# Attention half of a four-layer graph network: 1024-wide maxima, three query buffers, one block of sums and counts for two key tiles, keys interleaved with the first maxima

## The chip, the cores and the metric

The kernel runs on one core of one Trainium2 chip. The metric is device microseconds of one execution. Five engines work side by side, each through its own list of instructions in order: TensorE (PE; its weight loads are shown as PEld), VectorE (DVE), ScalarE (ACT), GpSimd (POOL) and SyncE (SP), which issues the loads and stores. They wait for one another through semaphores.

## The reference

Four layers follow one another on a graph of 4096 nodes with 128 features; after each the result is added to its input and normalised. The first three multiply features by the 4096 x 4096 matrix `adj` or its transpose (message passing, a gated unit, a degree-normalised convolution). The change concerns the fourth, attention of 4 heads of 32 with `adj` as its mask:

```python
q = (x @ Wq + bq).reshape(n, H, C)
k = (x @ Wk + bk).reshape(n, H, C)
v = (x @ Wv + bv).reshape(n, H, C)
attn = jnp.einsum('nhc,mhc->hnm', q, k) / np.float32(np.sqrt(C))
mask = adj == 0.0
neg = jnp.where(mask[None], -jnp.inf, attn)
m = jnp.max(neg, axis=-1, keepdims=True)
e = jnp.where(mask[None], 0.0, jnp.exp(neg - m))
alpha = e / jnp.sum(e, axis=-1, keepdims=True)
out = jnp.einsum('hnm,mhc->hnc', alpha, v)
x_r = x @ Ws + bs
beta = jax.nn.sigmoid(jnp.concatenate([out, x_r, out - x_r], axis=-1) @ Wb)
return beta * x_r + (1.0 - beta) * out
```

## The kernel before, in words

The first half of the program (to 1694 us) does the three propagating layers and is not touched. The second half works in 8 chunks of 512 queries (`CHUNK`, `NC`). Everything that follows is about it.

**Opening.** `keys(c)` (lines 971 to 987 on PE) turns the features of chunk c, multiplies them by the key weights for each head (L981) and by the value weights (L985); ScalarE and VectorE split each key into a rounded and a remaining part (L895, L1131). When all 8 chunks have their keys, the maxima of chunk 0 are found with nothing else beside them (`sides(prep, -1, 0, 0)`).

**Two passes over the scores.** The exponential needs each query's largest score first. So while chunk c is weighed, the maxima of chunk c+1 are prepared as "side" items:

- a side score (L1010) multiplies 128 queries of one head by 512 keys into one of four PSUM banks (4 to 7) that are used in turn; VectorE adds the mask of those queries and takes the maximum in one step (L1170, followed by a short read-out of 128x1);
- the query mask (`mask_q`, L1148) is made by VectorE from a load of 128x1024 of `adj`;
- when a query tile of 128 has all its maxima, five short VectorE steps (`row_maxima`, L1204 to L1209) split its maximum into a rounded and a remaining part in `spread`, TensorE turns them (L1015), and VectorE writes them as rows 96 and 97 of the queries `QA` (L1181);
- features, queries and residual of chunk c+1 are further side items (`x`, `query`, `xr`), the gate and the final turning of chunk c-1 too (`logit`, `turn`).

At the end of a chunk ScalarE copies all of `QA` to `QB` (L929), the queries that are weighed next.

**Weighing.** The loop is over 32 key tiles of 128. For each of the 4 heads `score` puts the key mask (L1043) and keys times `QB` (L1045) into one of two PSUM banks; ScalarE writes the exponential to `E` (L949). `sum_values` (L1054) multiplies a tile's exponentials by the values, one tile late. POOL adds the exponentials of two tiles (L880), and `count_pair` (L1065) sums the pair for the denominator. `mask_t` (L1143), 128x1024 for two key tiles, is made by VectorE.

**Finishing.** `divide` (L1224 to L1229), `mix` (L1233 to L1236) and `finish_norm` of chunk c-1 stand in VectorE's list at fixed tiles of chunk c.

The order on every engine is written out by hand: `side_order` hands side items to tiles (5 side scores a tile until the 128 of a chunk are used up), and `body` on each engine follows it. Chunks 1 to 6 are a hardware loop on PE, ACT and SP.

```python
for u, (h, kc) in enumerate((h, kc) for h in range(HEADS) for kc in range(KC)):
    rest.append(("score", t, h, kc))
...
count = (4 if t % 2 == 0 else 6) - busy.get(t, 0)
order[t] += rest[:count]
...
def side_bank(c, j):
    first = {0: PREP, NC: FINISH}.get(c, 0) if isinstance(c, int) else 0
    return bank(SIDE_BANKS + (first + j) % SIDES)
```

## Time and profile before

| what | value |
|---|---|
| median of 3 runs | 3215.24 us (3215.11 to 3224.3) |
| the profiled execution, its span | 3220.3 us (the profile states no other time of it) |
| mean granted TensorE clock | 0.960 |
| busy: PE, DVE, ACT, POOL | 93%, 82%, 54%, 46% |
| first half, unchanged code | to 1694.2 us |
| keys and values | 1694.2 to 1757.0 us |
| maxima of chunk 0 alone | 1757.0 to 1858.9 us |
| chunks 0 to 6, with maxima of the next | 1858.9 to 3070.7 us |
| chunk 7, without | 3070.7 to 3191.5 us |
| last counts, gate, norm, store | 3191.5 to 3220.3 us |

Times inside the profile are counted from the start of the span. PE's busy share says little here, since a matmul's length overlaps the next one; the distance from start to start is what it costs. A row of the timeline shows one group of like instructions: its start, its length, engine, line, operation, what it writes and reads, how many, and in brackets how long the engine sat idle before it and what released it. L numbers are lines of the kernel before.

### The profile page before, as it was taken

To read this page: it belongs to the slowest core of one execution; us is meant where nothing else is said; L and a number is where in the kernel's file an instruction comes from. 1 tells how busy PE (TensorE), PEld (TensorE's weight loads), DVE (VectorE), ACT (ScalarE), POOL (GpSimd) and SP (SyncE) were. 2 spreads that over 40 slices of the span, in tenths; PEclk is the share of its full clock that TensorE was granted. 3 is DMA by queue.
4 is the path that set the end of the run, shared out by engine and by line. 5 is a ranking of instruction groups with operands and counts; after the bars stand their busy time and mean duration, and the time that the engine had idled before them with its cause. 6 is when DMAs were issued, how large, how long until landed. Compare 5 with 4: busy or idle time off the path is not lost. (4 is left out here: it accounts for less than half of the span.)

```text
span 3220.3 us, 41843 instructions
## 1 busy us (share of the span) xinstructions
PE 2998.1 (93%) x13536; PEld 1826.0 (57%) x13536; DVE 2646.0 (82%) x3764; ACT 1740.7 (54%) x1877; POOL 1488.8 (46%) x823
## 2 busy tenths in 40 slices
PE   7999999999999999899997899998989998999997
PEld 6788887878777767678774433333333333333332
DVE  6888887888888867888888989897979797988931
ACT  5666666666666566566653044544444444444454
POOL 4555554455543434355432044454445444444454
PEclk9999999999999999999998599999999999999998
DMA  9999998999988867699971233332323232242211
GB/s 362 354 345 350 340 335 316 339 353 332 341 312 314 288 243 285 213 345 354 331 278 49 95 111 99 100 108 86 111 82 109 86 108 93 79 131 83 82 56 43
DMA packets 134504, 679.71 MB, mean 211 GB/s; under 512 B 13088, under 2 KB 18592, under 8 KB 68768
## 3 DMA queue, kind: packets, MB, share of 16 engines
q1 hardware_dynamic: 132640, 675.33, 58.9%
q8 instruction: 125, 2.05, 0.3%
q10 hardware_dynamic: 1664, 1.72, 0.2%
q14 instruction: 75, 0.61, 0.1%
HBM read 674.90 MB, written 2.10 MB: 210 GB/s over the span
## 5 line engine op out<-in xcount | busy, mean ns | idle before, releaser
L550 DVE TENSOR_TENSOR adj_lo<-raw,adj_hi 128x2048 fp32r<-128x2048 f32 x512 | 1197.9, 2360 | 248.0 <-ACT adj_hi L370 239.4
L370 ACT ACTIVATE adj_hi<-raw 128x2048 fp32r<-128x2048 f32 x512 | 977.8, 1916 | 486.5 <-DMA raw<-adj_t_dram 318.8
L880 POOL TENSOR_TENSOR E<-E 128x1024 f32<-128x1024 f32 x256 | 632.0, 2489 | 802.0 <-PE psum L1054 802.0
L949 ACT ACTIVATE E<-psum 128x512 f32<-128x512 f32 x1024 | 579.9, 596 | 665.0 <-PE psum L1045 651.0
L1170 DVE CUSTOM_DVE_ANT_0 masked<-psum,mask_q 128x512 bf16<-128x512 f32 x1024 | 648.9, 685 | 48.6 <-PE psum L1010 43.5
L450 PE MATMUL psum<-adj_hi,x_hi 128*128 128x512 f32 x2048 | 587.0, 409 | 41.3 <-POOL x_lo L333 20.6
L1045 PE MATMUL psum<-QB,K 98*128 98x512 f32 x1024 | 572.8, 593 | 0.0
L457 PE MATMUL psum<-adj_lo,x_hi 128*128 128x512 f32 x2048 | 555.5, 393 | 15.5 <-DVE adj_lo L550 15.0
L453 PE MATMUL psum<-adj_hi,x_lo 128*128 128x512 f32 x2048 | 558.4, 395 | 4.2 <-issue 4.2
L1010 PE MATMUL psum<-K,QA 96*128 96x512 f32 x1024 | 442.6, 484 | 46.4 <-DVE maxima L1170 34.6
L450 PEld LDWEIGHTS psum<-adj_hi,x_hi 128*128 128x128 f32 x2048 | 385.4, 191 | 151.5 <-issue 39.1
L457 PEld LDWEIGHTS psum<-adj_lo,x_hi 128*128 128x128 f32 x2048 | 385.4, 189 | 109.3 <-DVE adj_lo L550 29.2
L453 PEld LDWEIGHTS psum<-adj_hi,x_lo 128*128 128x128 f32 x2048 | 391.8, 191 | 89.0 <-issue 4.7
L1043 PE MATMUL psum<-mask_t,ident_b 128*128 128x512 bf16 x1024 | 406.1, 397 | 9.9 <-ACT E L949 9.7
L1010 PEld LDWEIGHTS psum<-K,QA 96*128 96x128 f32 x1024 | 200.6, 201 | 357.8 <-DVE maxima L1170 253.0
L331 POOL CAST x_hi<-U 128x256 fp32r<-128x256 f32 x128 | 166.0, 1297 | 362.4 <-PE psum L457 360.9
L1054 PE MATMUL psum<-E,values 128*32 128x512 f32 x2048 | 284.6, 629 | 0.0
L1043 PEld LDWEIGHTS psum<-mask_t,ident_b 128*128 128x128 bf16 x1024 | 100.6, 98 | 314.8 <-issue 174.5
L331 POOL CAST x_hi<-V 128x256 fp32r<-128x256 f32 x96 | 141.2, 1470 | 271.5 <-PE psum L457 271.2
L1143 DVE TENSOR_SCALAR mask_t<-raw_t 128x1024 bf16<-128x1024 f32 x128 | 181.4, 1418 | 103.2 <-PE psum L1045 97.2
L333 POOL TENSOR_TENSOR x_lo<-U,x_hi 128x256 fp32r<-128x256 f32 x128 | 212.6, 1661 | 18.9 <-POOL x_hi L331 0.4
L1045 PEld LDWEIGHTS psum<-QB,K 98*128 98x128 f32 x1024 | 209.8, 205 | 11.5 <-issue 11.0
(141 smaller groups left out, 2019.6 us busy)
## 6 DMA issues: line engine op xcount, KB each, us to landing
raw<-adj_t_dram SPq DMA_DIRECT2D x448, 1024.0 KB, 7.0
raw<-adj_dram SPq DMA_DIRECT2D x64, 1024.0 KB, 7.1
raw_q<-adj_dram SPq DMA_DIRECT2D x128, 512.0 KB, 3.6
raw_t<-adj_t_dram SPq DMA_DIRECT2D x128, 512.0 KB, 4.2
out_dram<-y SPq DMA_DIRECT2D x8, 256.0 KB, 2.5
w_sb<-weights_dram ACTq DMA_DIRECT2D x1, 960.0 KB, 8.9
X<-x_dram SPq DMA_DIRECT2D x1, 256.0 KB, 3.2
rows<-bias_rows_dram ACTq DMA_DIRECT2D x3, 64.0 KB, 11.3
```

The costliest lines, as they stand in the source:

```text
L331: pool.tensor_copy(x_hi[:, slots, :], source[:, n:n + 2, :]).then_inc(stage_hi, 1)
L370: act.activation(adj_hi[:, slot, :], raw[:, slot, :], ACT.Copy, **sums)\
L450: nc.tensor.matmul(accumulator(hs, b), x_hi[:, slot, :], adj_hi[:, slot, b * BANK:(b + 1) * BANK], start=first, stop=False)
L453: nc.tensor.matmul(accumulator(hs, b), x_lo[:, slot, :], adj_hi[:, slot, b * BANK:(b + 1) * BANK], start=False, stop=False)
L457: mm = nc.tensor.matmul(accumulator(hs, b), x_hi[:, slot, :], adj_lo[:, slot, b * BANK:(b + 1) * BANK], start=False, stop=final)
L550: nc.vector.tensor_tensor(adj_lo[:, slot, :], raw[:, slot, :], adj_hi[:, slot, :].bitcast(F32), ALU.subtract)\
L880: pool.tensor_tensor(E[:, q % 2, part_], E[:, q % 2, part_], E[:, 2, part_], ALU.add)\
L949: act.activation(E[:, exp_slot(t), h * CHUNK:(h + 1) * CHUNK], bank(h % 2), ACT.Exp)\
L1010: mm = nc.tensor.matmul(dst, QA[0:96, h, t * P:(t + 1) * P], K[0:96, h, kc * CHUNK:(kc + 1) * CHUNK], start=True, stop=True)
L1043: nc.tensor.matmul(bank(h % 2), ident_b[:, :], mask_t[:, (t // 2) % 2, t % 2, :], start=True, stop=False)
L1045: nc.tensor.matmul(bank(h % 2), K[0:98, h, t * P:(t + 1) * P], QB[0:98, h, :], start=False, stop=True).then_inc(scores_done, 1)
L1170: nc.vector.tensor_tensor_reduce(out=masked[:, j % 4, :], in0=src, in1=mask_q[:, t % 2, kc * CHUNK:(kc + 1) * CHUNK], scale=1.0, scalar=-3e38,
```

## The change

All of it is in the second half; the first half is the same code.

- A side score is 1024 keys wide: two products of 512 into two neighbouring banks, read by VectorE in one step. The four side banks are thus two slots (`SIDE_RING = 2`). A group is 4 heads of one query tile and one 1024-wide stretch; each pair of key tiles carries one group, 4 side scores, one after score 1 and one after score 2 of each tile. The maxima run two groups ahead (`LEAD = 2`).
- Queries lie in `Q[:, 3, ...]`, a ring of three chunks. The copy to `QB` is gone, and features, queries and residual are prepared two chunks ahead.
- The maximum is one row instead of two (`spread` is 97 wide), made by one negated reduction. ScalarE copies it, the turned features, the residual and the gate; VectorE did.
- `iteration(c, q)` on PE does two key tiles: their 8 scores with 4 side scores, then further side items (`extras`), then the sums of both tiles and the count of the pair before in one block.
- POOL makes `mask_t`, and the first 18 query masks; VectorE makes the other query masks, one in each pair, right behind the first wide reading. `mask_q` is a ring of four.
- The opening writes keys, values, the queries and residuals of chunks 0 and 1, and the maxima of chunk 0 into one list (`opening`): keys of later chunks stand between the maxima over earlier ones. Keys go through a ring of three banks.
- No hardware loops in this half: all 8 chunks are written out on every engine.

The diff, cut to its core:

```diff
+WIDE = 2 * BANK
+WIDES = N // WIDE
+MASKS = 4
...
-        QA = sb("QA", [P, HEADS, CHUNK], F32R)
-        QB = sb("QB", [P, HEADS, CHUNK], F32R)
+        Q = sb("Q", [P, 3, HEADS, CHUNK], F32R)
...
-        mask_q = sb("mask_q", [P, 2, N], BF16)
-        masked = sb("masked", [P, 4, CHUNK], BF16)
+        mask_q = sb("mask_q", [P, MASKS, WIDE], BF16)
+        masked = sb("masked", [P, 2, WIDE], BF16)
...
-        OUT_BANK, DEN_BANK = 2, 3
-        SIDE_BANKS, SIDES = 4, 4
+        KEY_BANK, KEY_RING = 1, 3
+        OUT_BANK, DEN_BANK = 2, 3
+        SIDE_BANK, SIDE_RING = 4, 2
+        GROUPS = NC * QT * WIDES
+        LEAD = 2
+        POOL_MASKS = QT * WIDES + LEAD
+        DIVIDE_AT, MIX_AT, NORM_AT, STORE_AT = 2, 8, 14, 15
...
+        def extras(c, q):
+            found = []
+            if c + 1 < NC and q in (2, 6, 10, 14):
+                found.append(("maximum", c + 1, (2, 6, 10, 14).index(q)))
+            if c + 2 < NC:
+                if q == 3:
+                    found.append(("x", c + 2))
+                if q in (4, 5, 8, 9):
+                    found.append(("query", c + 2, (4, 5, 8, 9).index(q)))
+                if q == 12:
+                    found.append(("xr", c + 2))
+            if c > 0 and q == 7:
+                found.append(("logit", c - 1))
+            if c > 0 and q == 11:
+                found.append(("turn", c - 1))
+            return found
...
+        def opening():
+            order = [("keys_x", 0)] + key_steps(0) + key_steps(1)
+            for k2 in range(WIDES):
+                rest = key_steps(2 * k2 + 2) + key_steps(2 * k2 + 3) if k2 + 1 < WIDES else []
+                count = len(rest)
+                for u in range(QT * HEADS):
+                    order.append(("score", QT * k2 + u // HEADS, u % HEADS))
+                    order += rest[u * count // 16:(u + 1) * count // 16]
...
@@ gpsimd
+                for c in range(NC):
+                    for q in range(PAIRS):
+                        if c + q > 0:
+                            add_pair(PAIRS * c + q - 1)
+                            make_mask_t(PAIRS * c + q + 1)
...
@@ tensor
+                def side(item):
+                    kind, n, dst = item[0], SIDE_NUMBER[item], side_slot(item)
+                    if n >= SIDE_RING:
+                        side_was_read(pe, SIDES[n - SIDE_RING])
...
+                def iteration(c, q):
+                    items = score_items(PAIRS * (c + 1) + q + LEAD)
+                    for half in range(2):
+                        t = 2 * q + half
+                        score(c, t, 0)
+                        score(c, t, 1)
+                        if items:
+                            side(items[2 * half])
+                        score(c, t, 2)
+                        if items:
+                            side(items[2 * half + 1])
+                        score(c, t, 3)
+                    for item in extras(c, q):
+                        side(item)
+                    sum_values(c, 2 * q)
+                    sum_values(c, 2 * q + 1)
+                    if c + q > 0:
+                        count_pair(PAIRS * c + q - 1)
...
@@ vector, in side() for a score
+                        nc.vector.tensor_tensor_reduce(
+                            out=masked[:, SIDE_NUMBER[item] % 2, :], in0=side_slot(item),
+                            in1=mask_q[:, g % MASKS, :], scale=1.0, scalar=-BIG / 10,
+                            op0=ALU.add, op1=ALU.max, accum_out=maxima[:, t, h, k2:k2 + 1])\
+                            .then_inc(side_read_dve, 1)
+                        if h == 0:
+                            make_mask_q(g + 1)
...
@@ vector
+                def iteration(c, q):
+                    items = score_items(PAIRS * (c + 1) + q + LEAD)
+                    for item in items[0:2]:
+                        side(item)
+                    if c > 0:
+                        if DIVIDE_AT <= q < DIVIDE_AT + QT:
+                            divide(c - 1, q - DIVIDE_AT)
+                        if q == MIX_AT:
+                            mix(c - 1)
+                        if q == NORM_AT:
+                            finish_norm(c - 1)
+                    for item in items[2:4]:
+                        side(item)
+                    for item in extras(c, q):
+                        side(item)
```

How the lists of three engines read in the middle of a chunk, before and now (L numbers of the changed kernel are its own).

TensorE before, a stretch of a chunk with its side scores (L1010), the block of sums (L1054), the block of counts (L1065) and a turned maximum (L1015), each block by itself:

```order
L1043 MATMUL psum<-mask_t,ident_b 128x512
L1045 MATMUL psum<-QB,K 128x512
L1010 MATMUL psum<-K,QA 128x512
L1043 MATMUL psum<-mask_t,ident_b 128x512
L1045 MATMUL psum<-QB,K 128x512
L1054 MATMUL psum<-E,values 32x512 x4
L1010 MATMUL psum<-K,QA 128x512 x2
L1065 MATMUL psum<-E,ones 32x512 x4
L1015 MATMUL psum<-ident,spread 98x128 x4
L1043 MATMUL psum<-mask_t,ident_b 128x512
L1045 MATMUL psum<-QB,K 128x512
```

TensorE now, from the last wide side score of a pair (L1074, two products) over the extra (L1082) and the block (L1128, L1140) to the next pair:

```order
L1074 MATMUL psum<-K,Q 128x512 x2
L1117 MATMUL psum<-mask_t,ident_b 128x512
L1119 MATMUL psum<-Q,K 128x512
L1082 MATMUL psum<-ident,spread 97x128 x4
L1128 MATMUL psum<-E,values 32x512 x8
L1140 MATMUL psum<-E,ones 32x512 x4
L1117 MATMUL psum<-mask_t,ident_b 128x512
L1119 MATMUL psum<-Q,K 128x512
L1117 MATMUL psum<-mask_t,ident_b 128x512
L1119 MATMUL psum<-Q,K 128x512
L1074 MATMUL psum<-K,Q 128x512 x2
L1117 MATMUL psum<-mask_t,ident_b 128x512
```

The sums of two tiles and the counts now stand together, behind the extra, and a side score is always two products into one slot.

VectorE before, in the same kind of stretch, readings of one product each (L1170) with a query mask (L1148) and a key mask (L1143) between them:

```order
L1170 ISA masked,maxima<-psum,mask_q 128x512
L1170 ISA maxima 128x1
L1148 TENSOR_SCALAR mask_q<-raw_q 128x1024
L1170 ISA masked,maxima<-psum,mask_q 128x512
L1170 ISA maxima 128x1
L1170 ISA masked,maxima<-psum,mask_q 128x512
L1170 ISA maxima 128x1
L1170 ISA masked,maxima<-psum,mask_q 128x512
L1170 ISA maxima 128x1
L1143 TENSOR_SCALAR mask_t<-raw_t 128x1024
```

VectorE now, the four wide readings (L1233) of one pair of key tiles and the query mask (L1221):

```order
L1233 ISA masked,maxima<-psum,mask_q 128x1024
L1233 ISA maxima 128x1
L1221 TENSOR_SCALAR mask_q<-raw_q 128x1024
L1233 ISA masked,maxima<-psum,mask_q 128x1024
L1233 ISA maxima 128x1
L1233 ISA masked,maxima<-psum,mask_q 128x1024
L1233 ISA maxima 128x1
L1233 ISA masked,maxima<-psum,mask_q 128x1024
L1233 ISA maxima 128x1
```

Four wide readings stand in place of eight to ten narrow ones, the query mask always follows the first of them, and the key mask has left VectorE.

POOL before, in the chunks (L880 adds the halves of a pair, L851 stages features, L131 is a norm's power):

```order
L880 TENSOR_TENSOR E<-E 128x1024 x14
L131 TENSOR_TENSOR norm_rstd<-norm_ve,minus_half 128x4
L880 TENSOR_TENSOR E<-E 128x1024 x18
L851 COPY xc<-V 128x512
L880 TENSOR_TENSOR E<-E 128x1024 x14
```

POOL now:

```order
L903 TENSOR_TENSOR E<-E 128x1024 x2
L886 TENSOR_SCALAR mask_t<-raw_t 128x1024
L903 TENSOR_TENSOR E<-E 128x1024 x2
L886 TENSOR_SCALAR mask_t<-raw_t 128x1024
L122 TENSOR_TENSOR norm_rstd<-norm_ve,minus_half 128x4
```

Behind the two additions of every pair now stands a key mask.

## Rows read from the trace of the kernel before

**Rows 1.** Windows: stretch, us, busy of five engines, granted clock, DMA share, GB/s

```profile
1694.20:1757.00 62.80, 49.07 (x172) 24.54 (x172) 53.93 (x105) 29.34 (x44) 24.05 (x21) 0.92 0.16 51
1757.00:1858.90 101.90, 86.16 (x152) 40.46 (x153) 97.30 (x301) 1.91 (x1) 0.00 (x0) 0.52 0.28 89
1858.90:3070.70 1211.80, 1127.11 (x5621) 447.97 (x5620) 1051.14 (x2390) 551.26 (x955) 561.31 (x235) 0.97 0.30 98
3070.70:3191.50 120.80, 113.86 (x640) 36.86 (x640) 27.61 (x42) 71.68 (x132) 76.23 (x34) 1.00 0.19 58
```

**Rows 2.** Timeline, TensorE, one key tile in the middle of chunk 3

```profile
2507.73 0.39 PE L1043 MATMUL psum<-mask_t,ident_b 128*128 128x512 bf16 x1
...
2508.20 0.39 PE L1043 MATMUL psum<-mask_t,ident_b 128*128 128x512 bf16 x1
...
2508.67 0.63 PE L1010 MATMUL psum<-K,QA 96*128 96x512 f32 x2
...
2509.14 0.39 PE L1043 MATMUL psum<-mask_t,ident_b 128*128 128x512 bf16 x1
...
2509.85 0.39 PE L1043 MATMUL psum<-mask_t,ident_b 128*128 128x512 bf16 x1
...
2510.41 1.06 PE L1054 MATMUL psum<-E,values 128*32 128x512 f32 x8
```

**Rows 3.** Timeline of the last chunk: scores, exponential, sums, counts, POOL

```profile
3172.77 0.39 PE L1043 MATMUL psum<-mask_t,ident_b 128*128 128x512 bf16 x1
...
3173.42 1.08 ACT L949 ACTIVATE E<-psum 128x512 f32<-128x512 f32 x2 [0.95 <-PE psum L1045]
...
3174.08 0.39 PE L1043 MATMUL psum<-mask_t,ident_b 128*128 128x512 bf16 x1 [0.22 <-ACT E L949]
...
3175.11 1.07 PE L1054 MATMUL psum<-E,values 128*32 128x512 f32 x8
...
3175.99 1.04 PE L1065 MATMUL psum<-E,ones 128*32 128x512 f32 x8
...
3176.36 4.71 POOL L880 TENSOR_TENSOR E<-E 128x1024 f32<-128x1024 f32 x2 [2.84 <-PE psum L1054]
...
3176.97 0.39 PE L1043 MATMUL psum<-mask_t,ident_b 128*128 128x512 bf16 x1
```

**Rows 4.** Timeline of chunk 3: a side product, its reading, and what follows

```profile
2501.04 0.69 DVE L1170 CUSTOM_DVE_ANT_0 masked<-psum,mask_q 128x512 bf16<-128x512 f32 x1
...
2501.79 0.19 PEld L1010 LDWEIGHTS psum<-K,QA 96*128 96x128 f32 x1 [0.38 <-DVE maxima L1170]
...
2513.07 0.49 PE L1010 MATMUL psum<-K,QA 96*128 96x512 f32 x1
...
2513.60 0.69 DVE L1170 CUSTOM_DVE_ANT_0 masked<-psum,mask_q 128x512 bf16<-128x512 f32 x1 [0.34 <-PE psum L1010]
```

**Rows 5.** Timeline: masks on VectorE that start while POOL adds

```profile
2217.60 5.16 POOL L880 TENSOR_TENSOR E<-E 128x1024 f32<-128x1024 f32 x2 [3.34 <-PE psum L1054]
...
2219.28 1.24 DVE L1143 TENSOR_SCALAR mask_t<-raw_t 128x1024 bf16<-128x1024 f32 x1
...
2511.65 4.71 POOL L880 TENSOR_TENSOR E<-E 128x1024 f32<-128x1024 f32 x2 [5.48 <-PE psum L1054]
...
2514.21 2.70 DVE L1148 TENSOR_SCALAR mask_q<-raw_q 128x1024 bf16<-128x1024 f32 x1
```

**Rows 6.** A query product in the timeline, then groups (L1148 of 1693 to 1855 us)

```profile
2200.58 1.02 PE L1005 MATMUL psum<-xt,wq_sb 128*96 128x512 f32 x2
...
2201.44 0.38 PE L1043 MATMUL psum<-mask_t,ident_b 128*128 128x512 bf16 x1
...
L1148 DVE TENSOR_SCALAR mask_q<-raw_q 128x1024 bf16<-128x1024 f32 x20 | 17.0, 851 | 0.0
...
L1226 DVE RECIPROCAL denom<-denom 128x128 f32<-128x128 f32 x32 | 30.3, 946 | 0.4
...
L851 POOL COPY xc<-V 128x512 f32<-128x512 f32 x16 | 9.8, 611 | 21.4 <-issue 11.3 <-PE psum L1001 6.6 <-PE psum L976 3.2
```

More of the change, by code:

```diff
@@ new lines, in key_steps @@
+        def key_steps(kc):
+            steps = [("key", kc, h) for h in range(HEADS)] + [("value", kc)]
+            if kc + 1 < KC:
+                steps.insert(1, ("keys_x", kc + 1))
+            if kc < 2:
+                steps += [("first_query", kc, h) for h in range(HEADS)] + [("first_xr", kc)]
+            return steps
+        def opening():
[6 more added lines that the diff above has]
+                    order += rest[u * count // 16:(u + 1) * count // 16]
+                    if k2 == WIDES - 1 and u % HEADS == HEADS - 1 and u > HEADS:
+                        order.append(("maximum", 0, u // HEADS - 1))
+            for g in range(LEAD):
+                order += score_items(QT * WIDES + g)
+                if g == 0:
+                    order.append(("maximum", 0, QT - 1))
+            return order
@@ new lines, in side_items @@
+        def side_items():
+            items = [item for item in opening() if item[0] in ("score", "maximum")]
+            for c in range(NC):
+                for q in range(PAIRS):
+                    items += score_items(PAIRS * (c + 1) + q + LEAD) + extras(c, q)
+            return items + [("logit", NC - 1), ("turn", NC - 1)]
+        RING_KEYS = [item for item in opening()
+                     if item[0] in ("key", "value", "first_query", "first_xr")]
+        SIDES = side_items()
+        KEY_NUMBER = {item: n for n, item in enumerate(RING_KEYS)}
@@ new lines, in graph_kernel, with counts @@
+        SIDE_NUMBER = {item: n for n, item in enumerate(SIDES)}
+        def counts(items, kinds):
+            mine = [item for item in items if item[0] in kinds]
+            return {item: n + 1 for n, item in enumerate(mine)}
+        KEY_HI = counts(RING_KEYS, ("key", "first_query"))
+        KEY_ACT = counts(RING_KEYS, ("first_xr",))
+        KEY_DVE = counts(RING_KEYS, ("key", "value", "first_query"))
+        SIDE_HI = counts(SIDES, ("query",))
+        SIDE_ACT = counts(SIDES, ("maximum", "x", "xr", "logit"))
```

709 lines of the change are left out of this document (335 added, 374 removed).

## The prediction

> **What bounds the kernel now.** I read the windows first, then the order of time inside a pair of key tiles, then single groups. In the windows [rows 1] the attention half has four parts: keys and values (62.8 us), the first chunk's maxima alone (101.9 us), the seven chunks that carry the next chunk's maxima (1211.8 us, 173.1 us each, 10.8 us for a pair of key tiles), and the last chunk, which carries none (120.8 us, 7.55 us a pair). Everything ahead of 1694.2 us is the same code before and after, and counts zero. In the first two parts VectorE is busy for 53.93 of 62.8 and 97.30 of 101.9 us: it bounds the opening. In the chunks TensorE is the one that is never far from full.
>
> TensorE's own needs there come from the starts, not from the lengths, which overlap. In the tile that starts at 2507.73 [rows 2] one score (mask product and key product) follows the other by 0.47 us; two products for the maxima take 0.47, so 0.235 each; the value block starts 0.56 behind the last score. In the last chunk [rows 3] a block of sums or counts followed by another takes 0.88, the last one 0.98 until the next score starts. The exponential starts 0.65 behind its score, and the score that reuses its bank 0.65 behind the exponential (3172.77, 3173.42, 3174.08). POOL's addition starts 1.25 behind the value block (3175.11, 3176.36) and takes 4.71 for both halves. VectorE reads a maximum product 0.53 behind its start, the next step follows 0.61 later [rows 4], and TensorE goes on 0.75 behind the start of that reading (2501.04, 2501.79).
>
> **The pair of key tiles, worked out for the change.** Let the first score of a pair start at 0. The order is: scores 0 and 0.47; wide product 0.94; score 1.41 (its bank is free at 1.30); wide product 1.88; score 2.35; then the second tile: score 2.82; the next waits for the exponential of the score at 2.35, so 3.65 instead of 3.29; wide product 4.12; score 4.59; wide product 5.06; score 5.53. Sums start 0.56 later, and 0.88, 0.88 and 0.98 bring the next pair to 8.83 us. That is TensorE's path with nobody late. One block of three in place of three blocks saves about 0.5 us in a pair (two entries of 0.09 to 0.2 and two exits of 0.1), and the last chunk pays for it: without wide products its eight scores wait on exponentials, 1.30 for every two, and the same sum gives 7.75 in place of 7.55.
>
> Now VectorE. A wide reading has 512 columns more. I take 0.61 + 0.53 = 1.14 us for it (the 0.53 is 512 columns at the rate that leaves 0.08 of the 0.61 fixed); the upper end is twice 0.61, 1.22. The first wide product is read at 0.94 + 0.235 + 0.53 = 1.71, so the query mask is tried at 2.85. POOL's two additions of the pair before run from -0.61 to 4.10 (the last value block starts 1.86 ahead of 0). **This is the step that decides.** In [rows 5] a mask step on VectorE that starts during POOL's addition lasts until 0.55 behind the end of POOL's running step: the one at 2514.21 took 2.70 us and ended at 2516.91, POOL at 2516.36; the one at 2219.28 ended at 2220.52, when POOL's first half was over. At 2.85 the second half is running, so the mask ends near 4.65, the second wide reading starts at about 4.6 and frees its slot 0.75 + 0.53 = 1.28 later, at 5.9. The wide ring has two slots: the fourth wide product of the pair needs that slot and was to start at 5.06. It starts at 5.9, all behind it moves by 0.86, and a pair takes **9.69 us**. Queued behind that product on TensorE stand the last score and the whole block.
>
> Extras stand between the last score and the block, and each needs the third wide reading (over at about 7.03, TensorE is there at 6.86: 0.17, or 2.1 us for 12 in a chunk). Their own time: seven full-precision products (four queries, one residual, two for the gate) at 0.86 [rows 6] make 6.0, and six sets of transposes, one pass of 512 columns instead of two, 0.43 each, make 2.6. The finishing of the chunk before lies on VectorE between the second and third reading, in four pairs that all have an extra and in two others: four reciprocals of 0.95 [rows 6], five steps on 512 columns that I bound by the same 0.95, and the last norm; about 9 us a chunk, and in this place each of it holds TensorE. A chunk then takes 16 x 9.69 + 8.6 + 2.1 + 9.0 = 174.7 us, against 173.1 now. What the merged block gives is spent on the ring.
>
> All chunks: chunk 0 has no finishing, 163.4; five times 174.7 is 873.5; chunk 6 runs its last two pairs without products and has fewer extras, 157.9; chunk 7 is 16 x 7.75 plus 2.2, 126.2. Together 1321.0, up to POOL's last addition 1320.4. Now this stretch is 1858.9 to 3191.5, 1332.6 us: **12 us less**. The 28.8 us behind it are the same steps in another order: zero. The copy of the queries at each chunk's start is in the 173.1 that I compare with.
>
> POOL gets the key mask (128x1024, one input). No such step of POOL is in the trace. From below: twice a copy of 128x512 at 0.61, 1.2 us; from above: one addition with two inputs, 2.36. I take 1.3, nearest to the copy. POOL is then busy 4.71 + 0.55 + 1.3 = 6.6 of 9.69 us, at the upper end 7.7: no cost. The mask for pair p+1 is ready near 6 and needed at 9.69. Loads stand two pairs ahead on SP's queue, each behind the mask that frees its buffer: hidden. ScalarE takes over the maximum and residual copies, some ten steps a chunk, in a stretch where it is busy 551 of 1212 us: hidden.
>
> **The opening.** VectorE's work there is 53.93 + 97.30 = 151.2 us. The 20 query masks go to POOL: -17.0 [rows 6]. The 128 narrow readings (78.1) become 64 wide ones (73.0): -5.1. The two groups that run ahead add eight readings, 9.1. Steps below 3 us that come and go about cancel. That makes 138.2, and the two stretches together leave VectorE 13.5 us idle now; with keys spread among the readings I keep half of it, 6.8: 145 in place of 164.7, **20 us less**. Keys cost TensorE 0.86 each, and POOL's 18 masks at 1.3 to 2.4 plus memsets end long before VectorE does. Bounds: 11 us if the idle time stays, 26 us if it goes.
>
> **The sum.** -12 - 20 = -32 us. The profiled execution spans 3220.3 us, 5 above the median of the runs, 3215.2, and inside their range; I carry the difference over: **3183 us**, with its own range 3150 to 3215 (the opening's bounds and about 0.25 us a pair).
>
> **Rivals.**
> A, faster: the mask slips in and the ring costs nothing. Then 0.86 us for each of 110 pairs, 95 us, comes off: 3088. For it: VectorE needs the mask only a pair later, and a mask that is tried before 1.75 waits for the first addition alone. Against it: 2.85 lies 1.1 us inside the second addition. The page SBUF — State Buffer of the Trainium skill, section "Who interferes with whom", says that whichever of the two issues first keeps the shared pair for its whole instruction and the other fully blocks, which would rule A out; the two rows at 2514.21 and 2219.28 agree. Chance 0.20.
> B, slower: a wide reading costs more than I take. Above about 1.3 us, say twice a whole narrow reading (0.69), 1.37, the second reading frees its slot 0.23 later and the third 0.45 later: 3.6 us for the pairs and 3 for the extras in a chunk, about 44 us in all, 3227. For it: the ring has two slots and every late reading is felt at once; against it: the 0.61 pace. Chance 0.15.
> C, slower: POOL becomes the bound. It decides once its mask costs over 9.69 - 4.71 - 0.55 = 4.4 us; at 6, a pair takes 11.3, in the last chunk too: some 240 us, 3420. Nothing in the trace prices a compare on POOL; the copy speaks against it. Chance 0.07.
> D, slower: TensorE's clock. The chunks run at a granted clock of 0.97, the keys at 0.92, and the maxima alone, where TensorE waits for VectorE at each product, at 0.52 [rows 1]: stretches with such waits ran partly at 1.2 GHz. Short waits at the ring in each pair could bring the chunks to 0.92: TensorE's 16 x (8.83 - 0.36) + 8.6 = 144 us of a chunk times 0.054, 7.8 us, times 7: 55 us, 3238. The Trainium skill's TensorE: Matmul & The Clock Gate, section "A second HAM failure mode: psum-queue depth-cycling", describes just that, micro-idling through bank cycling that makes the clock fall and return; by it D would be the rule. The chunks of before wait at a ring too, at 0.97. Chance 0.05.
> E, no change: gain and ring cancel, 3206 to 3225. Chance 0.08.
>
> **Numbers.** The forecast has 0.45: 0.39 beyond 0.3% (10 us, about what a measurement of this kernel can tell from no change), 0.06 within. Faster: 0.39 + A 0.20 = 0.59. Same: 0.06 + part of B 0.04 + E 0.08 = 0.18. Slower: B 0.11 + C 0.07 + D 0.05 = 0.23. The range, 3080 to 3240, takes in A, B and D and leaves out C and the tails.
>
> **What would show it.** Right: pairs of 9.6 to 9.9 us in the middle of a chunk, the query mask lasting about 1.8 us and ending behind POOL's second addition, TensorE idle by about 0.9 us ahead of the fourth wide product, pairs with reciprocals near 11.5, an opening of 140 to 150 us, 7.75 a pair in the last chunk. Wrong: masks of 0.7 us (A), wide readings over 1.3 (B), POOL busy over 90% (C), a granted clock below 0.95 in the chunks (D).

## The result, and the profile after

The changed kernel takes 3134.91 us (median; 3128.93 to 3147.15) against 3215.56 us for the kernel before on the same chip: ratio 0.9747, 95% interval 0.9723 to 0.9771, so 80.7 us less. The forecast was 3183, 32 less: the direction was right, the size less than half of what came. The profiled execution of the changed kernel spans 3126.9 us, 8 below its median.

The page of the changed kernel, part 1 and three groups of part 5:

```profile
span 3126.9 us, 37128 instructions
PE 2900.1 (93%) x13409; PEld 1829.8 (59%) x13528; DVE 2284.2 (73%) x2402; ACT 1757.2 (56%) x1915; POOL 2046.0 (65%) x953
...
L1233 DVE CUSTOM_DVE_ANT_0 masked<-psum,mask_q 128x1024 bf16<-128x1024 f32 x512 | 610.6, 1220 | 384.1 <-issue 259.0
L903 POOL TENSOR_TENSOR E<-E 128x1024 f32<-128x1024 f32 x256 | 603.3, 2377 | 168.8 <-PE psum L1128 165.4
...
L886 POOL TENSOR_SCALAR mask_t<-raw_t 128x1024 bf16<-128x1024 f32 x128 | 499.2, 3900 | 10.8
```

VectorE fell from 82% to 73%, POOL rose from 46% to 65%: a key mask on POOL takes 3.90 us in the mean, three times the value taken (1.3) and well above the upper bound (2.36).

Windows of the changed kernel by stage, columns as in [rows 1]: opening, chunk 0, chunks 1 to 5, chunk 6, chunk 7 up to POOL's last addition:

```profile
1687.92:1841.57 153.65, 116.92 (x340) 57.55 (x342) 136.24 (x251) 35.71 (x54) 91.09 (x31) 0.84 0.25 78
1841.57:1993.74 152.17, 147.83 (x775) 64.96 (x790) 94.47 (x156) 79.42 (x138) 131.35 (x46) 0.98 0.38 113
1993.74:2816.12 822.38, 759.01 (x3956) 328.46 (x4030) 523.31 (x890) 406.56 (x710) 697.12 (x246) 0.98 0.35 104
2816.12:2962.16 146.04, 139.47 (x766) 60.67 (x776) 93.80 (x155) 76.89 (x136) 137.13 (x49) 1.00 0.34 99
2962.16:3098.15 135.99, 115.96 (x625) 37.00 (x640) 20.28 (x26) 71.60 (x132) 131.99 (x49) 1.00 0.20 57
```

| stage | before | predicted | measured | off by |
|---|---|---|---|---|
| first half, same code | 1694.2 | 1694.2 | 1687.9 | -6.3 |
| opening | 164.7 | 145 | 153.7 | +8.7 |
| chunk 0 | 173.1 | 163.4 | 152.2 | -11.2 |
| chunks 1 to 5, each | 173.1 | 174.7 | 164.5 | -51 in all |
| chunk 6 | 173.1 | 157.9 | 146.0 | -11.9 |
| chunk 7 | 120.8 | 126.2 | 136.0 | +9.8 |
| behind the last addition | 28.8 | 28.8 | 28.8 | 0 |

The first half is the same code; its 6.3 us lie within what single executions of either kernel differ by (9 and 18 us), and in the runs below this half ends anywhere from 1683 to 1696 us. Chunks 0 to 6 gave 91 us, not 17 as expected, while the last chunk lost 15 in place of 5 and the opening gave 11 in place of 20.

The timeline of one plain pair in chunk 1 of the changed kernel shows why the chunks did so well:

```profile
2001.10 4.70 POOL L903 TENSOR_TENSOR E<-E 128x1024 f32<-128x1024 f32 x2
...
2002.57 0.39 PE L1117 MATMUL psum<-mask_t,ident_b 128*128 128x512 bf16 x1
...
2004.26 1.23 DVE L1233 CUSTOM_DVE_ANT_0 masked<-psum,mask_q 128x1024 bf16<-128x1024 f32 x1 [3.26 <-issue]
...
2005.41 0.95 DVE L1221 TENSOR_SCALAR mask_q<-raw_q 128x1024 bf16<-128x1024 f32 x1
...
2005.89 3.95 POOL L886 TENSOR_SCALAR mask_t<-raw_t 128x1024 bf16<-128x1024 f32 x1
...
2006.28 1.21 DVE L1233 CUSTOM_DVE_ANT_0 masked<-psum,mask_q 128x1024 bf16<-128x1024 f32 x1
...
2007.61 0.69 PE L1074 MATMUL psum<-K,Q 96*128 96x512 f32 x2
...
2008.68 1.93 PE L1128 MATMUL psum<-E,values 128*32 128x512 f32 x16
...
2009.93 4.70 POOL L903 TENSOR_TENSOR E<-E 128x1024 f32<-128x1024 f32 x2
...
2011.40 0.39 PE L1117 MATMUL psum<-mask_t,ident_b 128*128 128x512 bf16 x1
```

The pair takes 2011.40 - 2002.57 = 8.83 us, the schedule "with nobody late" to the hundredth. The query mask is tried 2.84 behind the pair's start, as forecast (2.85). But POOL's additions run from -1.47 to 3.23, not from -0.61 to 4.10: the mask waits some 0.4 us, the second reading starts at 3.71, its slot is free at 3.71 + 1.28 = 4.99, and the fourth wide product goes at 5.04, as scheduled. The margin is thin: with the query mask cut short (below) plain pairs take 8.77 to 8.79, some 0.05 less.

### The profile page after: what moved, and what is told of

Read it like the earlier page. It is cut to its first block and busy times, and to the rows that moved or that the text cites. A ratio compares the mean times of both kernels' runs of the same rounds, so it can differ in the third digit from the quotient of the medians.

```text
span 3126.9 us, 37128 instructions
## 1 busy us (share of the span) xinstructions
PE 2900.1 (93%) x13409; PEld 1829.8 (59%) x13528; DVE 2284.2 (73%) x2402; ACT 1757.2 (56%) x1915; POOL 2046.0 (65%) x953
## 5 line engine op out<-in xcount | busy, mean ns | idle before, releaser
L1233 DVE CUSTOM_DVE_ANT_0 masked<-psum,mask_q 128x1024 bf16<-128x1024 f32 x512 | 610.6, 1220 | 384.1 <-issue 259.0
L903 POOL TENSOR_TENSOR E<-E 128x1024 f32<-128x1024 f32 x256 | 603.3, 2377 | 168.8 <-PE psum L1128 165.4
L1119 PE MATMUL psum<-Q,K 97*128 97x512 f32 x1024 | 565.2, 584 | 4.8 <-POOL mask_t L886 3.1
L886 POOL TENSOR_SCALAR mask_t<-raw_t 128x1024 bf16<-128x1024 f32 x128 | 499.2, 3900 | 10.8
L322 POOL CAST x_hi<-U 128x256 fp32r<-128x256 f32 x128 | 197.9, 1546 | 317.7 <-PE psum L448 316.1
L1117 PE MATMUL psum<-mask_t,ident_b 128*128 128x512 bf16 x905 | 354.2, 391 | 41.3 <-ACT E L1005 35.8
L1074 PE MATMUL psum<-K,Q 96*128 96x512 f32 x1024 | 346.5, 422 | 29.0 <-DVE maxima L1233 28.3
L1128 PE MATMUL psum<-E,values 128*32 128x512 f32 x2048 | 257.0, 619 | 0.9 <-ACT E L1005 0.9
L1074 PEld LDWEIGHTS psum<-K,Q 96*128 96x128 f32 x1024 | 186.7, 195 | 113.7 <-DVE maxima L1233 86.7
L1119 PEld LDWEIGHTS psum<-Q,K 97*128 97x128 f32 x1024 | 206.9, 202 | 0.0
## 6 DMA issues: line engine op xcount, KB each, us to landing
rows<-bias_rows_dram ACTq DMA_DIRECT2D x3, 64.0 KB, 11.2
```

Source lines behind the costliest of these rows:

```text
L886: pool.tensor_scalar(mask_t[:, p % 2, :, :], raw_t[:, p % 2, :, :], 0.0, -BIG, ALU.is_equal, ALU.mult).then_inc(mask_t_ready, 1)
L903: pool.tensor_tensor(E[:, q % 2, part_], E[:, q % 2, part_], E[:, 2, part_], ALU.add)\
L1074: mm = nc.tensor.matmul(dst[:, half * BANK:(half + 1) * BANK], Q[0:96, c % 3, h, t * P:(t + 1) * P], K[0:96, h, k2 * WIDE + half * BANK:k2 ...
L1117: nc.tensor.matmul(bank(h % 2), ident_b[:, :], mask_t[:, (t // 2) % 2, t % 2, :], start=True, stop=False)
L1119: nc.tensor.matmul(bank(h % 2), K[0:97, h, t * P:(t + 1) * P], Q[0:97, c % 3, h, :], start=False, stop=True).then_inc(scores_done, 1)
L1233: nc.vector.tensor_tensor_reduce(out=masked[:, SIDE_NUMBER[item] % 2, :], in0=side_slot(item), in1=mask_q[:, g % MASKS, :], scale=1.0, sca ...
```

## The experiments

Each kernel below is the changed kernel with the edit shown. Ratios are to the kernel before, run beside it. A pair is measured from its first score to the next pair's, a chunk between ScalarE's copies of the sums at the chunks' starts. A plain pair has neither an extra nor finishing work. Theory T: TensorE's own path sets plain pairs since the mask hardly waits, and POOL's dear key mask sets only the last chunk.

### POOL's key mask, cut short

```diff
-pool.tensor_scalar(mask_t[:, p % 2, :, :], raw_t[:, p % 2, :, :], 0.0, -BIG,
+cols_ = CHUNK if p < 2 else 32
+pool.tensor_scalar(mask_t[:, p % 2, :, 0:cols_], raw_t[:, p % 2, :, 0:cols_], 0.0, -BIG,
```

> GpSimd's key mask is cut to 64 of its 1024 columns from the third pair on; the rest of the mask is left out. Theory T: with the change a plain pair is set by TensorE's own path, 8.83 us, because the query mask hardly waits; GpSimd's 4.70 + 3.95 + two gaps of 0.09 us happen to give 8.83 as well and set the time in the last chunk alone (8.48 there). Then plain pairs stay at 8.83 to 8.85, the last chunk falls to the 7.75 of the prediction, and the whole is 10 to 15 us below the changed kernel's 3135: 3120 to 3125. Rival R1: GpSimd sets the plain pairs too. Then they fall below 8.7, and the whole is 30 us or more lower, under 3105.

Measured: 3112.75 us, ratio 0.9667 (0.9651 to 0.9683). Plain pairs stay at 8.83, the last chunk falls to 7.69 a pair. R1 is out. The whole is a few us lower than T said: the pair with the norm falls from about 13 (11.49 in one chunk of five) to 10.48, because the norm's power (1.04) no longer stands in a full POOL list ahead of the next additions, on which the next query mask waits. In the changed kernel:

```profile
2133.63 1.04 POOL L122 TENSOR_TENSOR norm_rstd<-norm_ve,minus_half 128x4 f32<-128x4 f32 x1
...
2134.64 4.72 POOL L903 TENSOR_TENSOR E<-E 128x1024 f32<-128x1024 f32 x2
...
2137.94 1.97 DVE L1221 TENSOR_SCALAR mask_q<-raw_q 128x1024 bf16<-128x1024 f32 x1
...
2144.14 3.30 PE L1128 MATMUL psum<-E,values 128*32 128x512 f32 x16
```

The late mask is worth 1.0 us (11.49 against 10.48); the rest of the 13 are sums that take 3.30 in place of 1.92 behind it, at a lower clock (see the order of scores and products below). The last chunk first in the changed kernel, where TensorE waits for the mask, then here:

```profile
2992.89 3.63 POOL L886 TENSOR_SCALAR mask_t<-raw_t 128x1024 bf16<-128x1024 f32 x1
...
2996.58 0.39 PE L1117 MATMUL psum<-mask_t,ident_b 128*128 128x512 bf16 x1 [0.61 <-POOL mask_t L886]
...
2996.60 4.69 POOL L903 TENSOR_TENSOR E<-E 128x1024 f32<-128x1024 f32 x2
```

```profile
2992.53 0.43 POOL L887 TENSOR_SCALAR mask_t<-raw_t 128x64 bf16<-128x64 f32 x1
...
2995.44 4.70 POOL L904 TENSOR_TENSOR E<-E 128x1024 f32<-128x1024 f32 x2 [2.48 <-PE psum L1129]
```

There POOL is full: 4.69 + 3.63 + two gaps make 8.48 a pair. Here it waits 2.48 us for TensorE.

### The additions where the prediction had them

```diff
-pool.wait_ge(summed, NT * c + 2 * q + 1)
+pool.wait_ge(summed, NT * c + 2 * q + 2)
```

> GpSimd's additions wait for the sums of both tiles of a pair, as the prediction had it, not for those of the first. Theory T: the additions then start 0.87 us later, the query mask is tried inside the second half and ends 0.55 us behind it, the second wide reading and with it the fourth wide product are late, and a plain pair takes the 9.69 us of the prediction; 110 pairs by 0.5 to 0.86 us put the whole at 3190 to 3230. Rival R2: the lock of VectorE by GpSimd's addition costs nothing here wherever the additions stand: plain pairs stay within 0.1 us of 8.83 and the whole at 3125 to 3145.

Measured: 3239.62 us, ratio 1.0062 (1.0040 to 1.0083): the whole gain is gone. Plain pairs take 9.68 to 9.71, the forecast to a hundredth or two; R2 is out. Its timeline in chunk 1:

```profile
2018.41 4.72 POOL L903 TENSOR_TENSOR E<-E 128x1024 f32<-128x1024 f32 x2 [0.94 <-PE psum L1128]
2019.02 0.39 PE L1117 MATMUL psum<-mask_t,ident_b 128*128 128x512 bf16 x1
...
2021.86 1.82 DVE L1221 TENSOR_SCALAR mask_q<-raw_q 128x1024 bf16<-128x1024 f32 x1
...
2023.61 1.21 DVE L1233 CUSTOM_DVE_ANT_0 masked<-psum,mask_q 128x1024 bf16<-128x1024 f32 x1
...
2024.88 0.73 PE L1074 MATMUL psum<-K,Q 96*128 96x512 f32 x2 [0.65 <-DVE maxima L1233]
```

The additions start at -0.61, the mask lasts 1.82, the fourth product starts at 5.86 (forecast 5.9). One number in a wait, 0.86 us of phase, is worth 105 us; 110 pairs by 0.86 make 95 of them. It came out 10 us above T's range, since chunks 1 to 5 take 181 us: finishing work and a late mask meet in the pairs with a query product, which take 13.3 to 14.5 us in place of 10.9 to 11.9, in part because their sums run at the lower clock.

### Query masks cut short

```diff
-nc.vector.tensor_scalar(mask_q[:, g % MASKS, :], raw_q[:, g % 2, :], 0.0, -BIG,
+nc.vector.tensor_scalar(mask_q[:, g % MASKS, 0:64], raw_q[:, g % 2, 0:64], 0.0, -BIG,
```

(and POOL's own from the fifth on, likewise)

> All query masks, VectorE's one in each pair and GpSimd's in the opening behind the first four, are cut to 64 of 1024 columns; the rest of the mask is left out. Theory T: the mask step costs TensorE nothing: plain pairs stay at 8.83, the seven chunks with products together within 10 us. In the opening GpSimd's masks are not what holds VectorE: 153.7 us becomes 150 to 153. Rival R3: a mask step still costs the ring part of its length: plain pairs fall by 0.2 us or more, a chunk by 3 us or more. Rival R4: the dear masks of GpSimd (3.63 us each) are why the opening gave 11 us and not 20: it falls to 140 to 147.

Measured: 3099.48 us, ratio 0.9627 (0.9603 to 0.9650). T is half right. Plain pairs all but stay (8.77 to 8.79) and so does the opening (153.5: R4 is out), but a chunk falls from 164.5 to 158.2, the seven by 33 us in all, where T allowed 10: R3's chunk without R3's plain pairs. Each pair with finishing work and an extra loses 0.5 us (the first with a reciprocal 10.67 instead of 11.17), the one with the norm comes to 10.7, and no sums run at the lower clock any more. The mask costs 0.05 us by itself; it costs 0.5 us where finishing work stands behind it in the same ring.

### One block taken apart

```diff
                         score(c, t, 2)
+                        if half and c + q > 0:
+                            count_pair(PAIRS * c + q - 1)
...
-                    if c + q > 0:
-                        count_pair(PAIRS * c + q - 1)
```

> The counts of the pair before leave the merged block and stand by themselves between the third score of the second tile and the wide product behind it. Theory T: a block by itself costs TensorE an entry and an exit, 0.2 to 0.3 us in each pair of the first seven chunks: a plain pair takes 9.0 to 9.15, the whole 3155 to 3170. Rival R5: blocks cost nothing to enter and to leave, or lie in waits: plain pairs 8.8 to 8.85, the whole 3125 to 3145.

Measured: 3131.18 us, ratio 0.9725 (0.9703 to 0.9747). The price is T's (plain pairs 9.10, 0.27 more), the total R5's: pairs with reciprocals stay at 11.17 since TensorE waits at the ring there anyway, and those with the norm fall from 13 to 11.2 in three chunks of five. That fall is the lower clock, in which two sums ran here and seven in the changed kernel (one profile each): without it, merging would show a gain of some 5 us, an estimate from the lengths of these sums. It gains only in pairs where TensorE sets the time.

### Two scores, one wide product, in turn

```diff
                         score(c, t, 2)
+                        score(c, t, 3)
                         if items:
                             side(items[2 * half + 1])
-                        score(c, t, 3)
```

> The second wide product of each tile moves behind the fourth score: two scores, one wide product, two scores, one wide product. By the starts of the prediction's schedule the wait for the exponential in the middle of the pair goes, and TensorE's own path falls from 8.83 to 8.38 us. GpSimd still makes the key mask. Theory T: now GpSimd's 4.70 + 3.95 + two gaps of 0.09 us is the longest loop, so plain pairs stay between 8.75 and 8.85 although TensorE could be faster, pairs with an extra fall by 0.3 to 0.6, and the whole comes to 3095 to 3125. Rival R6: GpSimd holds nothing in the chunks: plain pairs fall to 8.4 to 8.5 at once, the whole to 3060 to 3085.

> The same order on TensorE, and GpSimd's key mask cut to 64 of its 1024 columns from the third pair on (the rest of the mask is left out). Theory T: with that loop gone plain pairs show TensorE's new path, 8.38 to 8.5, the last chunk 7.7 a pair; the whole is 40 to 50 us below the 3113 of the same cut in the old order: 3063 to 3075. Rival R7: the ring of two wide slots holds the pair (the fourth wide product stands at 5.17, its slot comes free at about 5.1, later when the query mask waits): plain pairs 8.6 to 8.85, the whole 3085 to 3110.

Measured: 3141.09 us, ratio 0.9779 (0.9743 to 0.9815), and 3098.57 us, 0.9646 (0.9612 to 0.9681). Both theories miss the first. Plain pairs do fall to 8.38, the new path; POOL, which recovers in longer pairs, holds only the third plain pair in a row (8.79). But a pair with an extra stays at 9.4 to 9.9, since the extra now stands right behind the fourth product and waits for its slot, and chunks get longer: 166.9. With the short mask, T's 8.38 and 7.69 come, and R7's total, for the same reason. Chunks 0 to 6 then take 1101 us in place of the 1112 of the same cut in the old order, while with the full mask they rise from 1121 to 1132: whether the order pays hangs on POOL's mask too. Where the time goes is in the windows of the first kernel: an ordinary stretch, a stretch of waits around a query product, the merged block, and what follows:

```profile
2206.00:2217.40 11.40, 9.95 (x51) 4.08 (x51) 7.73 (x12) 5.55 (x11) 9.20 (x4) 1.00 0.32 109
2217.40:2220.57 3.17, 1.27 (x2) 0.24 (x2) 3.12 (x6) 0.12 (x1) 1.46 (x1) 0.91 0.40 119
2220.57:2223.89 3.32, 3.32 (x21) 0.92 (x24) 0.78 (x2) 0.68 (x1) 1.20 (x1) 0.57 0.33 121
2223.89:2226.00 2.11, 2.11 (x16) 0.80 (x6) 0.00 (x0) 0.65 (x2) 2.11 (x2) 1.00 0.00 0
```

TensorE waits 1.97 us for the ring, and behind it the block runs at a granted clock of 0.57, near the lower level of 1.2 GHz: its two sums take 3.32 us and not 1.92. Sums of over 2.5 us stand 7 times in the chunks of the changed kernel, 16 times with the late additions, 19 times here, never with the short query masks. This is rival D, at single pairs. The Trainium skill's TensorE: Matmul & The Clock Gate, section "A second HAM failure mode: psum-queue depth-cycling", describes a clock that falls and returns where TensorE idles briefly between groups of matmuls; here it follows the waits of pairs with finishing work, not the plain ones. It does not follow each of them: behind a wait of 2.00 us in chunk 1 of the changed kernel the sums took 1.92. What decides between the two is not shown, and the counts are those of one execution each.

### Finishing work behind the fourth reading

```diff
-                    for item in items[0:2]:
+                    for item in items[0:4]:
                         side(item)
+                    for item in extras(c, q):
+                        side(item)
                     if c > 0:
...
-                    for item in items[2:4]:
-                        side(item)
-                    for item in extras(c, q):
-                        side(item)
```

> VectorE's finishing steps of the chunk before (four reciprocals, the multiplication, the mixing, the last norm) move from between the second and third wide reading to behind the fourth and the extras. Nothing else changes. Theory T: in their old place each holds a slot of the ring of two and with it TensorE, 11 to 13 us a chunk (the prediction had 9); behind the fourth reading they lie in VectorE's free time of nearly 4 us, but for the norm, whose four steps may still wait for GpSimd's additions: chunks 1 to 5 fall from 164 to 152 to 156 us, the whole to 3065 to 3090. Rival R8: they only make the next pair's first reading late: chunks stay above 160, the whole above 3110.

Measured: 3110.97 us, ratio 0.9686 (0.9659 to 0.9714), chunks 160.5: less than half of what T promised, and just inside R8's numbers. Pairs with reciprocals fall to the 9.46 to 9.91 of their extras alone, as T said. The pair behind the mixing rises from 9.90 to 16.3; there R8's late first reading came. The timeline there:

```profile
2077.91 5.17 POOL L903 TENSOR_TENSOR E<-E 128x1024 f32<-128x1024 f32 x2 [1.15 <-PE psum L1128]
2078.27 2.57 DVE L1288 TENSOR_TENSOR xr<-xr,att 128x512 f32<-128x512 f32 x1
2080.87 2.76 DVE L1289 TENSOR_TENSOR xr<-xr,beta 128x512 f32<-128x512 f32 x1
2083.16 3.95 POOL L886 TENSOR_SCALAR mask_t<-raw_t 128x1024 bf16<-128x1024 f32 x1
2083.66 1.41 DVE L1290 TENSOR_TENSOR xr<-xr,att 128x512 f32<-128x512 f32 x1
```

The three mixing steps, 0.69 each between the readings, now fall into the additions, and the first two wait for one half of them each. The Trainium skill's SBUF — State Buffer, section "Who interferes with whom", has this case: a VectorE step with two inputs from SBUF contends with a GpSimd step that reads SBUF. The additions agree, and the reciprocals, with one input, kept their 0.95 beside them. Beside the key mask, which reads SBUF too, page and rows agree only in part. The third step above starts 0.50 us behind the mask's start and took 1.41; in the middle of the mask, as in the changed kernel, all three took 0.68 or 0.69:

```profile
2078.89 3.95 POOL L886 TENSOR_SCALAR mask_t<-raw_t 128x1024 bf16<-128x1024 f32 x1
...
2080.43 0.68 DVE L1288 TENSOR_TENSOR xr<-xr,att 128x512 f32<-128x512 f32 x1
...
2081.14 0.69 DVE L1289 TENSOR_TENSOR xr<-xr,beta 128x512 f32<-128x512 f32 x1
```

### The key mask in one operation

```diff
-    raw_t[:, p % 2, :, :], 0.0, -BIG, ALU.is_equal, ALU.mult)
+    raw_t[:, p % 2, :, :], 0.0, None, ALU.is_equal)
```

(the diagonal of `ident_b` is -BIG in place of 1)

> GpSimd's key mask does one operation in place of two (equal to zero; the factor of -1e30 goes into the diagonal matrix that TensorE multiplies it with). It prices the disputed step. P1: each operation costs a pass of its own: the 3.63 us falls to 1.8 to 2.4, and the last chunk to 7.7 to 7.75 a pair, the whole to 3110 to 3120. P2: the price is not set by the number of operations: 3.5 to 3.65 us, the last chunk stays at 8.48, the whole at 3125 to 3145.

Measured: 3118.09 us, ratio 0.9707 (0.9671 to 0.9743); 7.70 a pair in the last chunk. The summary of the mask's line (shortest, median, longest in ns), in the changed kernel and here:

```profile
L886 POOL TENSOR_SCALAR mask_t<-raw_t x128: 3627/3953/4040, 1775.9 to 3088.2; 128x1024 bf16<-128x1024 f32 x128
```

```profile
L886 POOL TENSOR_SCALAR mask_t<-raw_t x128: 2757/3202/3244, 1773.6 to 3075.4; 128x1024 bf16<-128x1024 f32 x128
```

Neither P1 nor P2: the second operation costs 0.87 us, the rest 2.76, still more than an addition of two inputs (2.36). P1's consequences came, since 2.76 is short enough for the last chunk. With 64 columns, above, the step took 0.43: from there to 3.63 it is 3.3 ns a column.

### The opening's maxima in the banks of the keys

```diff
-items = [item for item in opening() if item[0] in ("score", "maximum")]
+items = [item for item in opening() if item[0] == "score"]
...
-                     if item[0] in ("key", "value", "first_query", "first_xr")]
+                     if item[0] in ("key", "value", "first_query", "first_xr", "maximum")]
```

> The four turned maxima of chunk 0 go through the banks that the keys used, not through the ring of two wide slots. Theory O: in the last quarter of the opening VectorE stands idle for 1.2 us at each of them, because the turned maximum holds one slot of two while the next wide product waits for the other; with its own bank the opening falls from 153.7 to 147 to 150 us. What is left of VectorE's idle time then lies ahead of the first reading, where there are no maxima to fill it. Chunks stay as they are; the whole 3125 to 3135. Rival R9: TensorE waits for the row maxima themselves, whatever bank: the opening stays at 152 to 155.

Measured in one run: 3121.3 us, 4 under the range; chunks are the same (164.4), and the opening takes 148.7. Theory O holds for the opening. Windows of the changed kernel's opening, up to the first reading, up to the last quarter's maxima, to the end:

```profile
1687.92:1726.43 38.51, 26.73 (x68) 11.62 (x69) 29.05 (x74) 13.89 (x21) 22.26 (x9) 0.78 0.34 110
1726.43:1811.00 84.57, 63.91 (x220) 32.57 (x218) 82.76 (x133) 19.46 (x30) 61.57 (x20) 0.99 0.23 70
1811.00:1841.57 30.57, 26.28 (x55) 13.37 (x56) 24.43 (x45) 2.36 (x4) 7.25 (x2) 0.50 0.20 60
```

VectorE is idle for 9.5, 1.8 and 6.1 us: keys among readings do fill its gaps, but only where there are readings.

### The key mask back on VectorE

```diff
@@ vector
                     for item in items[2:4]:
                         side(item)
+                    make_mask_t(PAIRS * c + q + 1)
@@ gpsimd
                             add_pair(PAIRS * c + q - 1)
-                            make_mask_t(PAIRS * c + q + 1)
```

> One part of the change undone: the key mask goes back to VectorE, behind the fourth wide reading of each pair (GpSimd makes only the first two). Theory T: VectorE is free there; GpSimd is left with its additions, so the last chunk falls to 7.7 a pair (12 us) and the power of the norm no longer stands behind a key mask (2.5 us in each of six chunks); but the mask meets the additions and ends 0.55 behind one of their halves. Plain pairs 8.8 to 8.9; the whole 3105 to 3125, so moving the mask to GpSimd was a loss of 10 to 30 us within the change. Rival R10: the mask's wait makes the next first reading late, and TensorE with it: pairs of 9.2 and more, the whole above 3140, and the move to GpSimd was part of the gain.

Measured: 3131.32 us, ratio 0.9749 (0.9717 to 0.9781): the changed kernel's own. Both miss. The last chunk gains its 13 us (7.69), but chunk 6 loses 10: some plain pairs take 10.3 where the mask, up to 2.89 us long, waits for the additions. In sum, moving the key mask to POOL was neither gain nor loss.

### Narrow readings

```diff
-nc.vector.tensor_tensor_reduce(out=masked[:, n % 2, :], in0=side_slot(item), ...
+for half in range(2):
+    part_ = slice(half * BANK, (half + 1) * BANK)
+    read = nc.vector.tensor_tensor_reduce(out=masked[:, n % 2, part_], in0=side_slot(item)[:, part_], ...
```

> One part of the change undone on VectorE alone: each wide slot is read in two steps of 512 columns, as before, not in one of 1024; TensorE's order and the ring stay. Theory T: two narrow steps follow each other by 0.61 each, so a slot takes 1.22 in place of 1.15 us and comes free 0.07 later: 71 of them add 5 us to the opening, plain pairs take 8.85 to 9.0, the whole 3140 to 3160. The width of the reading is then a small part of the gain. Rival R13: the width carries much of it: plain pairs above 9.2, the whole above 3170.

Measured: 3159.84 us, ratio 0.9837 (0.9805 to 0.9869). T holds, at its upper end: plain pairs 8.92, chunks 168.1, the opening 158.9; R13 is out. The width of the readings is worth 25 to 29 of the 81 us (the difference of the medians, and of the ratios). Some 8 of these are sums at the lower clock, 14 here and 7 in the changed kernel, one profile each.

### What the runs point to

The first kernel has the late reciprocals and norm, the mixing back between the readings, and the mask of one operation; the second adds the order of two scores and one wide product; the third the opening's maxima in the key banks.

```diff
+                    if c > 0 and q == MIX_AT:
+                        mix(c - 1)
                     for item in items[2:4]:
                         side(item)
                     for item in extras(c, q):
                         side(item)
+                    if c > 0:
+                        if DIVIDE_AT <= q < DIVIDE_AT + QT:
+                            divide(c - 1, q - DIVIDE_AT)
+                        if q == NORM_AT:
+                            finish_norm(c - 1)
```

> Reciprocals and norm stay behind the fourth reading; the three mixing steps, which waited there for GpSimd's additions, go back between the readings; the key mask has one operation. Theory T: chunks 1 to 5 take 155 to 158 us, the last chunk 7.7 a pair; the whole 3075 to 3092. Rival R11: the reciprocals only shift the wait to the next query mask, and the chunks stay at 160: the whole 3097 to 3110.

> The same, and the order of two scores, one wide product, two scores, one wide product. Theory T: plain pairs 8.38, pairs with an extra held by the ring at 9.45 as they were; seven chunks with five or six plain pairs by 0.45 us, 15 to 20 us: the whole is 10 to 20 below the kernel beside it. Rival R12: the new order makes pairs with finishing work dearer, as it did with the reciprocals between the readings: the whole is the same or up to 10 above.

> The best kernel so far (late reciprocals and norm, mixing between the readings, key mask of one operation, two scores and one wide product in turn) with the opening's maxima in the key banks. Theory O: the stages don't touch each other, so the gain of 5 us in the opening adds up: the opening 149 to 151, chunks 153.5 as they are, the whole 3046 to 3056. Rival R14: the opening's gain is lost in the first chunk, whose first scores then run at the lower clock for longer: the whole 3056 to 3064.

Measured: 3075.32 us, ratio 0.9577 (0.9551 to 0.9602); 3058.88 us, 0.9530 (0.9506 to 0.9553); 3051.76 us, 0.9500 (0.9470 to 0.9530). The expectations of T and O hold (chunks of 156.8 in the first, 153.5 in the second, an opening of 147.5 in the third, a little under its range), but the last step's gain is within the intervals. The order that lost time on the changed kernel wins 16 us once the reciprocals and the norm no longer stand between the readings and the key mask is cheaper: chunks 0 to 6 of the second kernel run at the full granted clock:

```profile
1838.94:2895.07 1056.13, 1011.74 (x5597) 452.58 (x5596) 712.81 (x1201) 538.95 (x984) 884.81 (x340) 1.00 0.35 111
```

## Why the prediction was right or wrong

**TensorE's path: right.** 8.83 a pair came out as 8.83, the last chunk's 7.75 as 7.69 once POOL let it; the prediction's own steps add up to 7.67 there (0.47, three times 1.30, 0.56 and 2.74).

**"The step that decides": wrong, and this is the step that failed.** It put POOL's additions at -0.61, 1.25 behind "the last value block". The 1.25 is right; the block is not. POOL's wait counts `2q + 1` sums, the first tile's. In the kernel before [rows 3] each tile's sums stood alone, and the row at 3175.11 was the first tile's already. In the merged block the first tile's sums stand 0.88 + 0.88 + 0.98 = 2.74 ahead of the next pair, so the additions start at -1.49 (measured -1.47) and the mask waits 0.4 us. With that one number the prediction's own schedule gives rival A, by a margin of 0.05 us at the fourth product. The late additions show that everything behind the step was sound: 9.69 forecast, 9.68 to 9.71 measured. The lock itself [rows 5] worked as described (the mask ended 0.56 behind the second half); only what it met was misplaced. Two smaller errors of the other sign hid a part of it, the opening (+9) and the last chunk (+10).

**Wide readings: right.** 1.15 us from one to the next (1.14 taken); the narrow ones cost what two of them were reckoned at.

**Extras and finishing: right to a few us.** An extra adds 0.65 to 1.1 us, the logit 1.97; about 11 in a chunk, as summed (8.6 + 2.1). Finishing adds 5.2 for the reciprocals with the multiplication, 2.0 for the mixing and 3.6 for the norm, some 11 where 9 were taken. The surplus is the norm's power in a full POOL list and the lower clock behind long waits. But finishing holds TensorE only where an extra waits for the same ring: in chunk 6, which has few extras, pairs with a reciprocal or the mixing and no extra take 8.82 to 8.84. The prediction's text lets each of them hold it; with all nine us its chunk 6 would come to 165, and its 157.9 has most of them left out without saying so.

**The key mask on POOL: wrong price, both bounds missed.** 3.63 alone, 3.95 with VectorE's mask in it, against 1.2 to 2.36. The bound from above was another operation, and a comparison with one input is dearer than an addition with two. Rival C's threshold (4.4) held for 9.69; at 8.83 POOL is exactly full in plain pairs (4.70 + 3.95 + 0.18) and over-full in the last chunk: 9.8 us lost there.

**The opening: a term mis-sized.** VectorE's work was right (138.2 against 136.24). Half of its idle 13.5 us was to go; 17.4 are left, 9.5 ahead of the first reading and 6.1 where turned maxima take one of two slots, as moving them showed (5 us). That is outside the prediction's bounds, whose lower one, with all the idle time left, is 13 us by its own terms and not 11.

**Rivals.** A was the case that came, dampened by the last chunk, the opening and the finishing. B is out (1.15 from one reading to the next). C holds in the last chunk only. D holds for seven blocks, some 1.25 us each. E is out: in plain pairs the ring cost almost nothing.

What the copy of the queries, now gone, the single maximum row, the copies on ScalarE and the written-out loops were worth, and the products' width apart from the readings', was not tried; a good part of the 81 us is thus not assigned to single parts of the change.

## What to carry to other kernels

When a block is merged, look up which count releases each waiter: the first part of a block can release an engine long before its end, and a phase of 0.86 us was worth 105 us here. Bound an operation that an engine has not yet run by a run of its own, not by another operation of that engine. In a ring of two slots, only work that frees a slot belongs between two readings; put the rest behind the last one, unless it has two inputs that would meet the other engine's lock.

## What was not expected of the hardware

On GpSimd a comparison and multiplication of 128x1024 with one input took 3.63 us, one operation less 2.76, while the addition with two inputs took 2.36. VectorE's steps with two inputs in SBUF (0.69 us) took 2.57 and 2.76 beside GpSimd's additions; in the middle of GpSimd's key mask they kept their length, and one that started 0.50 us behind its start took 1.41. And a single wait of about 2 us in a busy stretch was followed by a merged block at a granted clock of 0.57, though not each time.
